# Building the first two blocks of a CIN tower on chip instead of through DRAM copies

### What is the reference?

```python
e = jnp.stack([tbl_0[ids[:, 0]], ..., tbl_38[ids[:, 38]]], axis=1)      # (1024, 39, 16)
x0 = xk = e
for W in (f0, f1, f2):                    # (39*39, 128), then (128*39, 128) twice
    z = jnp.einsum('bfd,bgd->bfgd', x0, xk).reshape(b, f * g, d)
    xk = jnp.einsum('bpd,pm->bmd', z, W)
    outs.append(xk)
z = jnp.sum(jnp.concatenate(outs, axis=1), axis=-1)                     # (1024, 384)
h = jnp.maximum(jnp.concatenate([z, dense_ctx], axis=1) @ W_top1 + b_top1, 0.0)
h = jnp.maximum(h @ W_top2 + b_top2, 0.0)
y = h @ W_top3
```

### Which lines change?

For blocks 0 and 1 the stores to DRAM and the shifted loads are gone. VectorE spreads each gathered tile over 128 columns by a 0/1 mask, TensorE turns it by a matmul with a one-hot matrix, VectorE writes the columns four times side by side, and TensorE transposes eight windows of them into PSUM: the seven shifts and the base, which ScalarE copies to SBUF. The masks come from the identity matrix. The indices arrive in two parts, those of blocks 0 and 1 first; identity and W1 pieces are queued at the start on two queues; block 2's stores are the first on SyncE's queue after them. GpSimd forms the low parts of the last three W1 pieces after gathers 10 and 11 (counted from 0) instead of 13 and 14. The warm-up matmuls of TensorE change too.

```diff
+ONCHIP = 2
+IDS_FIRST = GATHER0[ONCHIP]
+FG = FIELDS_AT_ONCE[1]
...
-WARM_FIRST, WARM_SECOND, WARM_NEXT, WARM_LAST = 4, 1, 1, 2
-W1_BY_POOL = {13: (3,), 14: (4, 5)}
+WARM_FIRST, WARM_BETWEEN, WARM_SECOND, WARM_NEXT, WARM_LAST = 10, 3, 1, 1, 2
+W1_BY_POOL = {10: (3,), 11: (4, 5)}
...
-FIRST_TURN, FIRST_M0, FIRST_DIAG = 3, (7, 8), 6
-FIRST_Z, FIRST_L0 = (0, 0, 1), (5, 6, 7)
+FIRST_TURN, FIRST_ROT, FIRST_M0, FIRST_DIAG = 2, 4, (8, 8), 6
+FIRST_SPREAD, FIRST_COLS = 0, 1
+FIRST_Z, FIRST_L0 = (3, 3, 4), (6, 7, 8)
...
-            sp.dma_start(ids[:], a["ids"]).then_inc(s_ids, 16)
-            store_x(0)
+            sp.dma_start(ids[:, :, 0:IDS_FIRST], a["ids"][:, :, 0:IDS_FIRST]).then_inc(s_ids_first, 16)
+            sp.dma_start(ident[:], a["ident"]).then_inc(s_ident, 16)
+            load_w1(sp, 0)
+            sp.dma_start(ids[:, :, IDS_FIRST:], a["ids"][:, :, IDS_FIRST:]).then_inc(s_ids, 16)
             sp.dma_start(w0_swapped[0:KR], a["w0_swapped"]).then_inc(s_w0_in, 16)
-            for b in range(NB):
+            sp.dma_start(mask[:], a["mask"]).then_inc(s_masks, 16)
+            for p in (2, 4, 5):
+                load_w1(sp, p)
+            store_x(ONCHIP)
+            for b in range(ONCHIP, NB):
                 load_x(b)
-                if b == 1:
-                    load_w1(sp, 4)
-                    load_w1(sp, 5)
                 if b >= LATE_FROM:
                     for dst, src in LATE[LATE_AT_ONCE * (b - LATE_FROM):LATE_AT_ONCE * (b - LATE_FROM + 1)]:
                         sp.dma_start(dst, src).then_inc(s_late, 16)
                 if b + 1 < NB:
                     store_x(b + 1)
-                if b == 0:
...
-            pool.wait_ge(s_ids, 16)
-            nc.gpsimd.tensor_tensor(at_row[:], ids[:, 0], ids[:, 1], ALU.add).then_inc(s_at_row, 1)
+            pool.wait_ge(s_ids_first, 16)
+            nc.gpsimd.tensor_tensor(at_row[:, 0:IDS_FIRST], ids[:, 0, 0:IDS_FIRST], ids[:, 1, 0:IDS_FIRST], ALU.add)\
+                .then_inc(s_at_row, 1)
             pool.wait_ge(s_at_row, 1)
             todo = [(b, i) for b in range(NB) for i in range(GATHERS[b])]
             for n in range(GATHERS_BEFORE):
+                if n == IDS_FIRST:
+                    pool.wait_ge(s_ids, 16)
+                    nc.gpsimd.tensor_tensor(at_row[:, IDS_FIRST:], ids[:, 0, IDS_FIRST:], ids[:, 1, IDS_FIRST:], ALU.add)\
+                        .then_inc(s_at_row, 1)
+                    pool.wait_ge(s_at_row, 2)
                 gather(*todo.pop(0))
                 for p in W1_BY_POOL.get(n, ()):
...
                 act.wait_ge(s_turned, b + 1)
+                if b < ONCHIP:
+                    act.wait_ge(s_wrap, 2 * b + 1)
                 copy(x_cols[:, c0:c0 + n, :], m0_ps[:, 0:F * n].rearrange("p (c f) -> p c f", f=F)).then_inc(s_cols, 1)
+
+            def copy_base(b):
+
+                act.wait_ge(s_rot, 3 * b + 1)
+                if b > 0:
+                    act.wait_ge(s_z, NP * b)
+                copy(base_sb[0:KR], base_ps[0:KR]).then_inc(s_base_sb, 1)
 
...
             act.dma_start(w0[0:KR], a["w0"]).then_inc(s_w0_in, 16)
-            act.dma_start(ident[:], a["ident"]).then_inc(s_masks, 16)
-            act.dma_start(mask[:], a["mask"]).then_inc(s_masks, 16)
-            load_w1(act, 0)
             load_w1(act, 1)
-            act.wait_ge(s_w1_in[0], 16)
-            load_w1(act, 2)
+            load_w1(act, 3)
             w1_high(0)
+            move_cols(0)
+            copy_base(0)
             w1_high(1)
+            m0_high(0)
             w1_high(2)
-            move_cols(0)
-            m0_high(0)
...
                 n, w = KR, width(b)
-                if p == 0:
-                    dve.wait_ge(s_x[b], 32)
-                if p == 1:
-                    dve.wait_ge(s_x_rest[b], 16)
+                if b < ONCHIP:
+                    if p < 2:
+                        dve.wait_ge(s_rot, 3 * b + p + 2)
+                    if p == 0:
+                        dve.wait_ge(s_base_sb, b + 1)
+                    shifted, base = rotated(k0, k1)[0:n], base_sb[0:n].unsqueeze(1)
+                else:
+                    if p == 0:
+                        dve.wait_ge(s_x[b], 32)
+                    if p == 1:
+                        dve.wait_ge(s_x_rest[b], 16)
+                    shifted, base = x_rot[0:n, b % 2, k0:k1, 0:w], x_rot[0:n, b % 2, L0:L0 + 1, 0:w]
                 if b > 0:
                     dve.wait_ge(s_l0, b)
-                nc.vector.tensor_tensor(
-                    z[0:n, k0:k1, 0:w], x_rot[0:n, b % 2, k0:k1, 0:w],
-                    x_rot[0:n, b % 2, L0:L0 + 1, 0:w].broadcast_to([n, k1 - k0, w]), ALU.mult).then_inc(s_z, 1)
+                nc.vector.tensor_tensor(z[0:n, k0:k1, 0:w], shifted, base.broadcast_to([n, k1 - k0, w]), ALU.mult)\
+                    .then_inc(s_z, 1)
+
+            def selectors():
+
+                dve.wait_ge(s_ident, 16)
+                nc.vector.tensor_reduce(row_sel[:], ident[:].rearrange("p (f r) -> p r f", r=CR), AX.X, ALU.add)\
+                    .then_inc(s_sel, 1)
+                nc.vector.tensor_reduce(field_sel[:], ident[:].rearrange("p (f r) -> p f r", r=CR), AX.X, ALU.add)\
+                    .then_inc(s_sel, 1)
+
+            def spread_rows(b, i):
+
+                n, col = gather_rows(b, i), GATHER0[b] + i
+                dve.wait_ge(s_gather[col], 16)
+                dve.wait_ge(s_sel, 2)
+                if b > 0:
+                    dve.wait_ge(s_turned, b)
+                nc.vector.tensor_tensor(e_x[0:n, i].rearrange("p (r d) -> p r d", d=D),
+                                        emb[0:n, col].unsqueeze(1).broadcast_to([n, CR, D]),
+                                        row_sel[0:n].unsqueeze(2).broadcast_to([n, CR, D]), ALU.mult).then_inc(s_e_x, 1)
+
+            def wrap_cols(b):
+
+                dve.wait_ge(s_turned, b + 1)
+                if b > 0:
+                    dve.wait_ge(s_rot, 3 * b)
+                nc.vector.tensor_copy(x_wrap[:].rearrange("p (w f) -> p w f", f=F),
+                                      m0_ps[:, 0:F].unsqueeze(1).broadcast_to([P, 4, F])).then_inc(s_wrap, 1)
+                dve.wait_ge(s_wrap, 2 * b + 1)
+                nc.vector.tensor_copy(x_base[:].rearrange("p (s f) -> p s f", f=XP),
+                                      x_wrap[:, 0:XP].unsqueeze(1).broadcast_to([P, SH, XP])).then_inc(s_wrap, 1)
...
-            dve.wait_ge(s_masks, 32)
-            nc.vector.tensor_copy(x_diag[:, :, F, :], mask[:].unsqueeze(1).broadcast_to([P, CHUNKS, HR]))\
-                .then_inc(s_mask_field, 1)
+            selectors()
+            spread_rows(0, 0)
+            spread_rows(0, 1)
+            spread_rows(0, 2)
+            wrap_cols(0)
             w1_low(0)
-            w1_low(1)
-            w1_low(2)
             dve.wait_ge(s_w0_in, 32)
             nc.vector.tensor_tensor(w0[0:KR], w0[0:KR], w0_swapped[0:KR], ALU.add).then_inc(s_w0, 1)
             for p in range(NP):
                 products(0, p)
+            w1_low(1)
             m0_low(0)
             layer0_sums(0)
+            w1_low(2)
+            dve.wait_ge(s_masks, 16)
+            nc.vector.tensor_copy(x_diag[:, :, F, :], mask[:].unsqueeze(1).broadcast_to([P, CHUNKS, HR]))\
+                .then_inc(s_mask_field, 1)
 
             for b in range(NB):
                 for n, u in enumerate(x for x in UNITS if x[0] == b):
+                    if b == 0 and n == FIRST_SPREAD:
+                        for i in range(GATHERS[1]):
+                            spread_rows(1, i)
+                    if b == 0 and n == FIRST_COLS:
+                        wrap_cols(1)
...
+            def place_cols(b, i):
+
+                n = gather_rows(b, i)
+                pe.wait_ge(s_e_x, GATHER0[b] + i + 1)
+                if b > 0 and i == 0:
+                    pe.wait_ge(s_sums0, b)
+                last = nc.tensor.matmul(m0_ps[:, FG * i:FG * (i + 1)], e_x[0:n, i], field_sel[0:n, 0:FG],
+                                        start=True, stop=True)
+                if i == GATHERS[b] - 1:
+                    last.then_inc(s_turned, 1)
+
+            def rotate_x(b):
+
+                pe.wait_ge(s_wrap, 2 * b + 2)
+                pe.wait_ge(s_cols, b + 1)
+                if b > 0:
+                    pe.wait_ge(s_z, NP * b)
+                nc.tensor.transpose(base_ps[0:KR], x_base[:], ident[:]).then_inc(s_rot, 1)
+                for k in range(L0):
+                    last = nc.tensor.transpose(rotated(k, k + 1)[0:KR, 0], x_wrap[:, SH * k:SH * k + KR], ident[:])
+                    if k in (2, L0 - 1):
+                        last.then_inc(s_rot, 1)
...
-            pe.wait_ge(s_masks, 32)
-            pe.wait_ge(s_w1_in[0], 16)
-            keep_warm(WARM_FIRST, u_ps[:, UR - 1], w1_in[:, 0:FU].rearrange("p f m -> p (f m)"))
-            turn_x(0)
+            pe.wait_ge(s_ident, 16)
+            keep_warm(WARM_FIRST, u_ps[:, UR - 1, 0:P], ident[:])
+            for i in range(GATHERS[0]):
```

(58 more changed lines are left out.)

### What does the profiler show before the change?

One profiled execution on the slowest core, in us unless ns is written; L12 is line 12 of the kernel. 1 busy time (PEld: TensorE's weight loads), 2 busy tenths in 40 slices (PEclk: granted clock), 3 DMA queues, 4 the chain that ended last, 5 costly groups with the idle time before them and its releaser, 6 DMA issues.

```text
span 198.7 us, 3062 instructions; the slowest of 8 cores (193.2 to 198.7 us)
## 1 busy us (share of the span) xinstructions
PE 175.7 (88%) x846; PEld 139.2 (70%) x846; DVE 134.5 (68%) x369; ACT 122.5 (62%) x430; POOL 141.6 (71%) x128
## 2 busy tenths in 40 slices
PE   0190879199999999999999999999999999999995
PEld 0130758078788778877787787768878778768994
DVE  0054339196894997699779949994997898980002
ACT  0070149424886796698679767975897898861002
POOL 0778678884799599999999998998896488260000
PEclk9999699759999999999999999999999999997999
DMA  5687883828246111992396249452200000000000
GB/s 116 208 190 131 159 181 82 139 29 189 35 89 131 17 13 8 221 293 39 54 232 138 20 108 268 119 109 48 64 0 3 2 0 2 0 2 3 0 3 0
DMA packets 35112, 17.11 MB, mean 86 GB/s; under 512 B 22761, under 2 KB 33302, under 8 KB 35094
## 3 DMA queue, kind: packets, MB, share of 16 engines
q1 hardware_dynamic: 32895, 14.52, 33.7%
q10 hardware_dynamic: 855, 2.07, 3.8%
q0 software_dynamic: 1344, 0.32, 2.7%
HBM read 15.62 MB, written 1.28 MB: 85 GB/s over the span
## 4 chain that ended last, share of the span: by engine, by line
PE 77%; DMA 8%; issue 7%; SPq 5%; DVE 2%; DVEq 0%
PE u_ps L727 19%; PE u_ps L731 17%; PE u_ps L728 17%; PE m_ps L707 11%; PE g_ps_low L756 5%; DMA x_block<-emb 4%; DMA x_rot<-x_block 3%; PE g_ps_low L746 3%; SPq L325 3%; PE u_ps L761 2%; PE m_ps L696 1%; SPq L341 1%; DVE z L562 1%; PE u_ps L788 1%; SPq L338 1%
## 5 line engine op out<-in xcount | busy, mean ns | idle before, releaser
L444 ACT ACTIVATE prod<-u_ps,x_cols 128x128 f32<-128x128 f32 x300 | 85.6, 382 | 26.1 <-PE u_ps L731 22.4
L592 DVE SCALAR_TENSOR_TENSOR acc_v<-u_ps,x_cols,acc_v 128x128 f32<-128x128 f32 x284 | 77.9, 340 | 18.8 <-issue 18.6
L391 POOL TENSOR_TENSOR acc_p<-acc_p,prod 128x512 f32<-128x512 f32 (+1 forms) x50 | 63.5, 1269 | 13.0 <-ACT prod L444 7.0
L727 PE MATMUL u_ps<-w_hi,m_hi 128*128 128x512 f32 (+1 forms) x160 | 69.6, 435 | 0.4 <-DVE acc_v L592 0.2
L728 PE MATMUL u_ps<-w_lo,m_hi 128*128 128x512 f32 (+1 forms) x160 | 63.0, 394 | 0.0
L731 PE MATMUL u_ps<-w_hi,m_lo 128*128 128x512 f32 (+1 forms) x160 | 63.0, 394 | 0.0
L368 POOL DMA_INDIRECT emb<-in_tables,at_row x42 | 46.5, 1108 | 8.7 <-issue 5.0
L727 PEld LDWEIGHTS u_ps<-w_hi,m_hi 128*128 128x128 f32 x160 | 30.6, 191 | 9.7 <-DVE acc_v L592 2.8
L731 PEld LDWEIGHTS u_ps<-w_hi,m_lo 128*128 128x128 f32 x160 | 30.5, 191 | 6.6
L728 PEld LDWEIGHTS u_ps<-w_lo,m_hi 128*128 128x128 f32 x160 | 30.6, 191 | 5.2
L562 DVE TENSOR_TENSOR z<-x_rot 120x768 f32<-120x768 f32 (+3 forms) x30 | 25.2, 872 | 10.0 <-DMA x_rot<-x_block 10.0
(11 more groups left out here) (56 smaller groups left out, 121.8 us busy)
## 6 DMA issues: line engine op xcount, KB each, us to landing
x_rot<-x_block SPq DMA_DIRECT2D x6, 480.0 KB, 7.8
x_rot<-x_block SPq DMA_DIRECT2D x6, 360.0 KB
w<-in_w SPq DMA_DIRECT2D x4, 512.0 KB
g<-in_w ACTq DMA_DIRECT2D x3, 512.0 KB, 6.8
x_rot<-x_block SPq DMA_DIRECT2D x4, 240.0 KB, 3.9
x_block<-emb SPq DMA_DIRECT2D x24, 32.0 KB
wt<-in_wt SPq DMA_DIRECT2D x1, 768.0 KB
x_rot<-x_block SPq DMA_DIRECT2D x4, 180.0 KB
```

The costliest lines, as they stand in the source:

```text
L391: nc.gpsimd.tensor_tensor(acc_p[:, slot, 0:n], before, prod[:, POOLED.index(u) % PR, 0:n], ALU.add)\
L444: return nc.scalar.activation(dst, src, ACT.Copy, **kw)
L592: nc.vector.scalar_tensor_tensor(acc, u_ps[:, i % UR, M * f:M * (f + 1)], x_cols[:, c, FU * g + f:FU * g + f + 1], acc, ALU.mult, ALU.add)\
L727: nc.tensor.matmul(bank, m_hi, w_hi, start=True, stop=False)
```

### How long did it take before?

| | before |
|---|---|
| time, median of 3 runs | 199.0 us (198.51 to 200.25) |
| profiled execution: its time, span of the slowest core | 200.5 us, 198.7 us |
| spans of the 8 cores | 193.2 to 198.7 us |
| busy share: PE, PEld, DVE, ACT, POOL | 88%, 70%, 68%, 62%, 71% |
| chain that ended last | PE 77%, DMA 8%, issue 7%, SPq 5%, DVE 2% |
| hardware DMA queue | 32,895 packets, 14.52 MB |

### Faster or slower?

Run time went up by 3.2%.

The changed kernel takes 206.01 us (median of 4 runs, 204.56 to 206.92). The kernel before, beside it on the same chip, takes 198.75 us (198.48 to 200.25). The ratio is 1.0325, with a 95% interval of 1.0241 to 1.0409: about 3% slower. The profiled execution took 206.0 us; its slowest core, core 7, spans 204.2 us, and the eight cores lie between 195.7 and 204.2.

What follows compares the result with a forecast made beforehand. The prediction took block 2's arrival at TensorE to set the end. Landing 3.1 us earlier plus 2 us from calmer DMA queues made 5 us in all, for 194.0 us, likely between 190.5 and 197.0.

Steps and rivals of the forecast that it cites:

- Block 2's data comes 5 us earlier: Block 2's DRAM round trip: lands 3.1 us earlier by earlier stores, plus 2 us from calmer DMA queues, 5 in all.
- The added work falls into time in which TensorE waits: TensorE before block 2: 3 one-hot products and 8 transposes per on-chip block, with evictions, fit into its waiting.
- An earlier first product only lengthens the wait: TensorE's first product, at 24.45 us before: bringing it forward alone only lengthens the wait for block 2.
- W1 queued up front delays the gathers: Strongest way to no gain: gathers and stores 5 us later, block 2 lands at 40, time 199 us; no separate chance.
- TensorE restarts at the granted 0.56 before block 2: TensorE still idles before block 2, so it restarts there at granted clock 0.56 as before and wins nothing.
- The span follows the landing of block 2: Block 2's start on TensorE moves the span nearly one for one: 36.44 gives 195.5 us, 39.98 gives 198.7.

### Why was the prediction wrong?

The prediction was 194.0 us, faster. The kernel takes 206.01 us against 198.75, a ratio of 1.0325.

**The main cause.** Building the first two blocks on chip put two new waits on TensorE's in-order line, ahead of block 2, so that TensorE itself, no longer block 2's data, decides when block 2 is turned: at 47.31 us on the slowest core, against 39.98 before. The first wait is for VectorE's copy of block 0's columns, which starts some 4 us late on the slowest core: TensorE's last product for it, or the product's signal, comes late there, with GpSimd's gathers beside it. The second, 2.8 us on that core, is for the spread of block 1, which stands on VectorE behind a mask copy that a GpSimd operation beside it stretches from 0.20 to 2.33 us; behind it TensorE's granted clock is 0.50 for 5.6 us more. With only the gathers made to wait for the copy the ratio fell to 1.0144, with only the spread moved ahead of the mask copy to 1.0169. With that spread moved and the copy put on ScalarE it fell to 1.0031, so the two waits together, measured on different chips, are about 2.9 of the 3.25 per cent.

Point by point:

- *Block 2's data comes 5 us earlier.* Right in the changed kernel, and more: on the slowest core its loads are issued from 24.70 us on, where the chain had the load at 32.47 before, and TensorE no longer waits for them.
- *The added work falls into time in which TensorE waits.* This is the step that failed. It counted the durations of the added matmuls and copies and let them fill the wait before block 2. They were put in a line of dependences over three engines instead, and the line waits in TensorE's order. From the first W1 product to the turn of block 2 it was 10.9 us (1.1 of them a wait for block 1) and 4.65 of waiting for block 2 on the slowest core; now it is 18.0, and no wait for block 2 is left to fill. With the spread moved ahead of the mask copy it was 13.2 to 13.6 us on all cores: the added work by itself is 2.3 to 2.7 us over the 10.9, and the second wait with the low clock behind it 2.4 to 4.8. With block 1 built through DRAM again the stretch was 13.0 to 14.6 us, the ratio still 1.0223, with block 0's copy late on three cores, the three slowest.
- *An earlier first product only lengthens the wait.* It was not earlier. It came at 29.27 us on the slowest core (24.45 before), and on the eight cores between 22.48 and 29.27 (22.34 to 25.06 before), with the latest where the copy was late. The prediction had taken for granted that building on chip is at least as fast as the trip through DRAM. Even with every copy on time, when the gathers were made to wait for it, the first product came at 24.3 to 26.8 us. With W1 held back as well, the spread moved and the copy on ScalarE it was earlier, at 19.5 to 23.3.
- *W1 queued up front delays the gathers.* This was named as the way to no gain, and it is real but the smaller part: on the slowest core the data of block 0's first gather are used 8.0 us after its issue instead of 5.4. Holding W1 back without more showed no gain (a median of 205.78 us), since the cores with the late copy set the time. With the spread moved and the copy on ScalarE it seems worth about 1.4 per cent (1.0031 against 0.9888, on two chips).
- *TensorE restarts at the granted 0.56 before block 2.* Wrong, in the kernel's favour at the turn: with no idle time just before it the clock is 1.00 there (2.4 GHz), and 1.8 us come back. TensorE idles earlier instead: at 18 to 23 us, behind which it runs at 0.50 (1.2 GHz) up to its first W1 product, and before the products of block 1, behind which it runs at 0.50 from 33.93 to 39.50 us.
- *The span follows the landing of block 2.* Right once the line is free. With the spread early, W1 held and the copies on ScalarE the turn again waited for block 2's data, at 36.51 us on the slowest core (39.98 before, on another chip), and the time fell to 198.11 us from the 200.78 of the kernel before beside it, a ratio of 0.9888 and so about 2.2 us. That is what the idea was worth here, a little under half of the 5 us forecast.

On the mask copy the Trainium skill has a rule. Its page "SBUF — State Buffer", section "SBUF: two separate sides", says that VectorE and GpSimd share one pair of SBUF ports and that "The shared pair is an **exclusive lock**, not a bandwidth split": where VectorE works in a mode that uses two ports, or with two SBUF inputs against a GpSimd operation that reads SBUF, the operation that starts second is blocked until the first has finished. The trace agrees: the copy of 64 elements starts 0.15 us after GpSimd's operation and ends 0.05 us after it. In which mode it ran is not shown.

What stays open is how the gathers make the copy of block 0 late. The copy itself is not held up: on the slowest core it starts 0.02 us after the semaphore that TensorE's last product raises, and it is this semaphore that rises 4.1 us after the drawn, modelled end of the product. So the product runs long or its signal is late; which of the two, and by what path, no run shows. That the gathers cause it is shown: with them out of the way the copy starts 0.33 to 0.48 us behind the start of its product on all cores of two runs; with them beside it, on the chip of one of these two but with the spread moved and W1 held back as well, up to 8.3 us. The loading of instructions is an unlikely rival: in the changed kernel no core has a packet on its instruction queues in the first 30 us of the span. Why it hits cores 5 to 7 on one chip and cores 0 to 3 on others is open too, and that putting the copy on ScalarE helped may owe as much to the gathers, which moved with it. The section "Who interferes with whom" of the Trainium skill's page "SBUF — State Buffer" lets VectorE meet GpSimd only in modes that use two ports, or with two SBUF inputs. This copy has no SBUF input, and the trace does not contradict the section, since the copy itself is not held up.

### What carries over to other kernels?

Work that is moved on chip to free a queue must be costed as a chain, engine by engine, in the order in which the in-order engine meets it: "it fits into the idle time" holds only if each of its inputs is ready when that engine gets there. Before a small copy, or the product that it waits for, becomes a link of the critical chain, look at what GpSimd does in the same microseconds, gathers included, and change the order of one or the other. Ask which signal a late operation waited for before you call its engine slow. Count a wait of TensorE with the granted clock behind it: 2.8 us of waiting cost 4.8 on the slowest core. Look at all cores, too: the copy was 4 us late on the slowest core and on time on the fastest.

### What did the runs show of the hardware that was not expected?

- The copy that waits for TensorE's last product of block 0 started up to 8.3 us after the start of that product on some cores, in runs in which GpSimd issued indirect gathers beside it (0.95 us each, 0.27 apart), and 0.33 to 0.48 us on all cores of the two runs in which the gathers were held back. It was the semaphore that rose late: the copy followed it by 0.02 us. In most of the longest delays the copy came 2.1 to 2.4 us after the issue of the last gather had ended, otherwise while gathers were still being issued. The profile shows the longest of these as idle time released by "remote", none as a wait for GpSimd.
- VectorE and GpSimd meet in a way that looks different in the profile: the blocked operation is drawn as busy. The mask copy lasts 2.33 us instead of 0.20, three spreads 3.55 instead of 0.71, beside one `w_lo` operation of GpSimd of 2.4 us.
- With all six pieces of W1 queued at the start, instead of two and a third behind the first, the first gather took 8.0 to 8.9 us on the eight cores from its issue to the first use of its data, instead of 3.7 to 5.4. With four pieces held back it took 4.6 to 7.2.
